# Graph attention on one core: one more add on VectorE joins the two sums of probabilities ahead of the denominator matmuls, with a new order of work

### What does this kernel compute?

```python
Q = einsum('bnd,hde->bhne', x, Wq); K, V likewise     # x: (8, 1024, 128), float32
scores = einsum('bhne,bhme->bhnm', Q, K) / sqrt(32)
scores = where(adj[:, None] > 0, scores, -inf)          # adj: (8, 1024, 1024), int32
heads  = einsum('bhnm,bhme->bhne', softmax(scores), V)
y      = concat(heads) @ Wo.T + bo
out    = layernorm(x + y)
```

### What was edited?

After the last add of a step, VectorE adds `prob_sums[:, 1]` into `prob_sums[:, 0]` (item "join", after score tile 5 of the next step, thus 15 times), and TensorE makes the denominators from that single sum. The very last step keeps its own path. The add on VectorE is that of key tile 6 where it was that of key tile 3. Masked tiles: VectorE writes two a step where it wrote three, ScalarE 13 where it wrote 17, and TensorE therefore 17 where it made 12. TABLE is a new order; the cut below has its items of adds, denominators, projection and first maxima. A branch for masks on GpSimd, which no item used, is gone.

```diff
 TABLE = [
...
-    (8, ("values", 7)), (8, ("drain",)), (8, ("denoms",)), (8, ("turn", "denoms")), (8, ("recip",)),
-    (11, ("add", 1)), (15, ("add", 2)), (21, ("q",)), (21, ("add", 3)), (21, ("v",)), (22, ("k",)),
-    (22, ("divide",)), (22, ("add", 5)), (23, ("add", 6)), (23, ("add", 7)), (24, ("project",)),
+    (5, ("join",)), (7, ("q",)), (9, ("drain",)), (9, ("values", 7)), (9, ("denoms",)), (9, ("turn", "denoms")),
+    (12, ("recip",)), (13, ("add", 1)), (18, ("add", 2)), (21, ("divide",)), (24, ("project",)),
+    (25, ("add", 3)), (26, ("add", 5)), (30, ("add", 6)), (31, ("k",)), (31, ("v",)), (31, ("add", 7)),
...
-BY_VECTOR = (4, 7, 28)
-VECTOR_ADDS = (3,)
-BY_SCALAR = (5, 6, 8, 9, 10, 11, 12, 13, 17, 22, 23, 24, 25, 27, 29, 30, 31)
-EARLY = (5, 6, 8, 11, 13, 17, 24, 31)
-GPSIMD_MASKS = ()
+BY_VECTOR = (5, 25)
+VECTOR_ADDS = (6,)
+BY_SCALAR = (7, 9, 10, 12, 14, 15, 16, 17, 23, 24, 29, 30, 31)
+EARLY = (7, 9, 12, 15, 17, 29, 31)
...
                     else:
-                        pe.wait_ge(sums_added[0], s * ADDS)
-                        pe.wait_ge(sums_added[1], s * ADDS)
+                        pe.wait_ge(sums_joined, s)
+                        summands = [prob_sums[:, 0]]
...
                 if kind == "add" and (s == LAST or item[1] in VECTOR_ADDS):
                     add_group(dve, nc.vector, s, item[1])
+                if kind == "join":
+                    dve.wait_ge(sums_added[0], s * ADDS)
+                    dve.wait_ge(sums_added[1], s * ADDS)
+                    nc.vector.tensor_tensor(prob_sums[:, 0].rearrange("p h n -> p (h n)"),
+                                            prob_sums[:, 0].rearrange("p h n -> p (h n)"),
+                                            prob_sums[:, 1].rearrange("p h n -> p (h n)"), ALU.add).then_inc(sums_joined, 1)
```

More of the change, by code:

```diff
@@ L21 @@
 TABLE = [
[L22 to L31, removed]
@@ L32 @@
-    (23, ("add", 6)), (23, ("low", "k")), (23, ("add", 7)), (23, ("copy", "v")), (24, ("project",)),
-    (25, ("mask", 2, 1)), (26, ("values", 3)), (26, ("max", 2, 0, 0)), (27, ("max", 2, 0, 1)), (27, ("stats",)),
-    (28, ("values", 4)), (28, ("values", 5)), (29, ("max", 2, 0, 2)), (31, ("max", 2, 0, 3)), (31, ("pow",)),
-]
-BY_VECTOR = (4, 7, 28)
-VECTOR_ADDS = (3,)
-BY_SCALAR = (5, 6, 8, 9, 10, 11, 12, 13, 17, 22, 23, 24, 25, 27, 29, 30, 31)
-EARLY = (5, 6, 8, 11, 13, 17, 24, 31)
-GPSIMD_MASKS = ()
+    (0, ("cols", 1, 1)), (0, ("fill", "q", 0)), (1, ("cols", 1, 0)), (2, ("cols", 1, 2)), (2, ("mask", 1, 2)),
@@ new lines @@
+    (2, ("max", 1, 1, 0)), (3, ("fill", "q", 3)), (3, ("fill", "k", 2)), (4, ("fill", "k", 0)), (4, ("max", 1, 1, 1)),
+    (4, ("norm", 2)), (4, ("values", 6)), (5, ("join",)), (6, ("max", 1, 1, 2)), (7, ("q",)), (7, ("copy", "q")),
+    (9, ("drain",)), (9, ("values", 7)), (9, ("low", "q")), (9, ("denoms",)), (9, ("turn", "denoms")),
+    (9, ("mask", 1, 3)), (10, ("max", 1, 1, 3)), (11, ("max", 1, 2, 0)), (11, ("fill", "q", 1)), (12, ("recip",)),
+    (12, ("values", 0)), (12, ("max", 1, 2, 1)), (13, ("max", 1, 2, 2)), (13, ("add", 1)), (14, ("values", 1)),
@@ new lines @@
+    (14, ("max", 1, 2, 3)), (17, ("max", 1, 3, 0)), (17, ("fill", "k", 1)), (18, ("add", 2)), (18, ("fill", "q", 2)),
+    (18, ("max", 1, 3, 1)), (18, ("mask", 2, 0)), (18, ("fill", "k", 3)), (20, ("max", 1, 3, 2)),
+    (21, ("max", 1, 3, 3)), (21, ("divide",)), (22, ("values", 2)), (22, ("shift",)), (22, ("cols", 1, 3)),
+    (23, ("shift_row",)), (23, ("mask", 2, 1)), (23, ("max", 2, 0, 0)), (24, ("project",)), (25, ("stats",)),
+    (25, ("add", 3)), (26, ("add", 5)), (26, ("values", 3)), (26, ("max", 2, 0, 1)), (29, ("max", 2, 0, 2)),
@@ L54, in build_kernel @@
+    (29, ("values", 4)), (30, ("add", 6)), (31, ("k",)), (31, ("values", 5)), (31, ("v",)), (31, ("copy", "v")),
+    (31, ("copy", "k")), (31, ("low", "k")), (31, ("add", 7)), (31, ("pow",)), (31, ("max", 2, 0, 3)),
+]
+BY_VECTOR = (5, 25)
+VECTOR_ADDS = (6,)
+BY_SCALAR = (7, 9, 10, 12, 14, 15, 16, 17, 23, 24, 29, 30, 31)
+EARLY = (7, 9, 12, 15, 17, 29, 31)
 def build_kernel(nc, x, x_cols, adj, wq, wk, wv, wo_t, bo, out):
@@ L255, in build_kernel @@
         drained = sem("drained")
+        sums_joined = sem("sums_joined")
         denoms_ready = sem("denoms_ready")
@@ L282, in stacks_full @@
             eng.wait_ge(stacks_loaded[h], 16 * (STACK_DMAS * b + STACK_DMAS // 2))
-        def by_gpsimd(s, item):
-            return item[2] in GPSIMD_MASKS and s >= 0
         def mask_free(eng, to, c):
@@ L405, in part @@
                     add_group(pool, nc.gpsimd, s, item[1])
[L406 to L411, removed]
                 if item[0] == "norm" and s - item[1] < LAST:
@@ L588, in part @@
                         nc.scalar.copy((q_hi if what == "q" else k_hi)[:], job[slot][:]).then_inc(hi_ready, 1)
-                if kind == "mask" and not by_gpsimd(s, item):
+                if kind == "mask":
                     to, c = s + item[1], item[2]
```

### What does the profiler show before the change?

How to read it: one execution, slowest core, us unless ns; L and a number is a source line. 1 busy time by engine, 2 the same in 40 slices (tenths; PEclk the granted TensorE clock), 3 DMA queues, 4 the chain that set the end, 5 groups by cost and what they waited for, 6 DMA issues and landing times.

```text
span 579.4 us, 9615 instructions
## 1 busy us (share of the span) xinstructions
PE 539.9 (93%) x2824; PEld 267.9 (46%) x2824; DVE 466.4 (81%) x830; ACT 506.8 (87%) x907; POOL 431.4 (74%) x219
## 2 busy tenths in 40 slices
PE   5486799999999999999999999999999999899883
PEld 2233354545454454545544454545454554444331
DVE  1485577998889888989889888988999888888384
ACT  3033699999999999999999999999999999999991
POOL 5400457698896979697997979697988979798924
PEclk9656799999999999999999999999999999999998
DMA  3995686359955997369945997289744995331011
GB/s 138 213 248 132 162 203 164 94 140 231 205 137 112 212 230 187 86 160 257 186 128 115 229 223 182 58 186 259 164 145 115 231 207 137 110 75 39 2 36 37
DMA packets 111491, 89.45 MB, mean 154 GB/s; under 512 B 75984, under 2 KB 93008, under 8 KB 111440
## 3 DMA queue, kind: packets, MB, share of 16 engines
q1 hardware_dynamic: 110576, 87.13, 63.0%
q0 software_dynamic: 576, 1.57, 1.2%
q10 hardware_dynamic: 288, 0.13, 0.1%
HBM read 42.40 MB, written 4.46 MB: 81 GB/s over the span
## 4 chain that ended last, share of the span: by engine, by line
PE 81%; issue 7%; POOL 4%; SPq 3%; ACT 2%; DMA 2%; DVE 1%; ACTq 0%; POOLq 0%; DVEq 0%
PE job L494 22%; PE scores L469 20%; PE heads_acc L479 19%; PE scores L468 7%; PE job L500 5%; PE job L523 4%; SPq L314 2%; PE job L507 2%; PE job L535 2%; POOL prob_sums L328 2%; ACT probs L558 1%; DMA adj_in<-adj 1%; DMA wk_sb<-wk 1%; POOL concat L423 1%; POOL rstd L430 1%
## 5 line engine op out<-in xcount | busy, mean ns | idle before, releaser
L635 DVE CUSTOM_DVE_ANT_0 masked_scores<-job,mask 128x1024 bf16<-128x1024 f32 x256 | 302.7, 1219 | 24.1 <-PE job L494 21.2
L558 ACT ACTIVATE probs<-scores 128x512 f32<-128x512 f32 x512 | 281.8, 601 | 21.7 <-PE scores L469 17.9
L469 PE MATMUL scores<-q_stack,k_stack 97*128 97x512 f32 x512 | 228.0, 497 | 6.5 <-ACT scores L567 4.5
L328 POOL TENSOR_TENSOR prob_sums<-probs 128x2048 f32<-128x2048 f32 x30 | 138.1, 4602 | 104.2 <-ACT probs L558 101.4
L328 POOL TENSOR_TENSOR prob_sums<-prob_sums,probs 128x2048 f32<-128x2048 f32 x45 | 206.8, 4596 | 11.3 <-ACT probs L558 6.3
L494 PE MATMUL job<-k_stack,q_stack 96*128 96x512 f32 x512 | 178.7, 433 | 12.5 <-DMA k_stack<-k_lo 6.5
L567 ACT ACTIVATE scores<-mask_cols 128x512 f32<-128x512 bf16 x272 | 160.8, 616 | 3.3
L494 PEld LDWEIGHTS job<-k_stack,q_stack 96*128 96x128 f32 x512 | 95.2, 200 | 86.4 <-DVE row_max L635 37.4
L479 PE MATMUL heads_acc<-probs,values 128*32 128x512 f32 x1024 | 130.3, 604 | 0.0
L469 PEld LDWEIGHTS scores<-q_stack,k_stack 97*128 97x128 f32 x512 | 99.1, 194 | 66.2 <-ACT probs L558 32.1
L593 ACT ACTIVATE mask<-adj_in,masked 128x1024 bf16<-128x1024 int32 x64 | 73.5, 1150 | 22.8 <-DMA adj_in<-adj 16.6
(11 more groups left out here) (48 smaller groups left out, 282.1 us busy)
## 6 DMA issues: line engine op xcount, KB each, us to landing
adj_in<-adj SPq DMA_DIRECT2D x64, 512.0 KB, 4.3
q_stack<-q_hi SPq DMA_DIRECT2D x64, 128.0 KB, 4.2
k_stack<-k_hi SPq DMA_DIRECT2D x56, 128.0 KB, 2.7
x_t<-x_cols SPq DMA_DIRECT2D x8, 512.0 KB, 3.9
q_stack<-q_lo SPq DMA_DIRECT2D x32, 128.0 KB, 3.8
x_res<-x SPq DMA_DIRECT2D x16, 256.0 KB, 4.0
out<-y_norm SPq DMA_DIRECT2D x16, 256.0 KB, 3.0
k_stack<-k_lo SPq DMA_DIRECT2D x28, 128.0 KB, 3.2
```

What stands on the lines that cost most here:

```text
L328: ops.tensor_tensor(prob_sums[:, i].rearrange("p h n -> p (h n)"), before.rearrange("p h n -> p (h n)"), probs[:, g % RING].rearrange("p h ...
L469: nc.tensor.matmul(bank[:], k_stack[par][:, h, mt * P:mt * P + P], q_stack[par][:, half, h, :], start=False, stop=True, skip_group_check=t ...
L558: nc.scalar.activation(probs[:, (t // H) % RING, t % H, :], scores[(s * TILES + t) % 3][:], ACT.Exp, scale=SCALE).then_inc(probs_ready, 1)
L635: nc.vector.tensor_tensor_reduce(out=masked_scores[:, slot, :], in0=job[slot][:], in1=mask[:, c, :], scale=1.0, scalar=LOWEST, op0=ALU.sub ...
```

### What were the times without the change?

| | before |
|---|---|
| time, median of 3 (lowest to highest) | 582.08 us (581.16 to 584.35) |
| the profiled execution's own time | 581.25 us |
| its span | 579.4 us |
| busy over the span: PE, ACT, DVE, POOL | 93%, 87%, 81%, 74% |
| busy from 244 to 280 us: PE, ACT, DVE, POOL | 36.00, 34.94, 31.27, 31.82 us |
| granted TensorE clock from 244 to 280 us | 1.00 |
| chain that ended last, share by engine | PE 81%, issue 7%, POOL 4%, SP queue 3%, ACT 2%, DMA 2%, DVE 1% |
| score matmuls (L469), busy | 228.0 us in 512 |
| row-maximum reductions (L635), busy | 302.7 us in 256 |
| denominator matmuls (L523), busy | 30.4 us in 256 records |

### What happened to the run time?

The kernel now needs 1.8% more time.

| | before | after |
|---|---|---|
| time, median | 581.62 us | 592.99 us |
| ratio to before, 95% interval | | 1.0183 (1.0139 to 1.0228) |
| span of the profiled execution | 579.4 us | 590.3 us |
| start to the first transpose of denominators | 99.4 us | 95.3 us |
| from there to the 13th | 385.6 us | 398.1 us |

The changed kernel is slower by 1.8%. The 12 steady steps between the first and the 13th transpose lose 12.6 us, 1.05 us each; the start gains 4.1 us and the end loses 2.4 us. One of the 12 steps, 35.1 us long, has a wait of TensorE for the load of the node features in it (1.1 us); the others take 32.5 to 33.9 us where before they took 31.4 to 33.0.

The account below looks back on a forecast made before the run. The prediction took TensorE and ScalarE to bound the steady steps together. From 582 us it added 4 for TensorE's net extra work and took off 8 for gaps closed, giving 578 us, between 568 and 590.

Parts of the forecast that it names:

- That TensorE had gaps for ScalarE to give back: Steady steps: earlier probabilities from ScalarE would remove 0.5 us a step of true TensorE gaps, 8 us in sixteen steps.
- small waits and joints: TensorE's steady steps: its work comes to some 31.2 of 32.3 us, leaving about 1 us a step.
- TensorE's own balance: TensorE per step: 1.2 us more for five masked tiles, 0.95 us less for denominators; net 0.25 us more, 4 us in all.
- That the rest of the order could be left out of the sum: Whole kernel: the forecast summed 582 plus 4 minus 8 us, with no term for regrouped values matmuls.
- VectorE's extra 1.6 us: VectorE per step: an add of 2.25 us more, a masked tile of 0.69 us less, partly falling into its transpose wait.
- The way to the other side: VectorE stands at the new add, row maxima late; TensorE loses 0.6 us a step besides 0.25: 590 us; slower had 0.31.

### Why was the prediction wrong?

Forecast 578 us, between 568 and 590, and faster; measured 593 us and slower by 1.8%.

**That TensorE had gaps for ScalarE to give back** is the step that failed. The sum took 0.5 us a step, 8 us in all, from weight loads that waited 32.1 us for probabilities, on the thought that TensorE and ScalarE bound the steps together and that about 1 us of a step was small waits and joints. In the kernel before, the chain of waits through its steady steps, 99 to 485 us, holds no piece but TensorE's: those waits of weight loads lay under running matmuls. The joints aren't waits for ScalarE either. The matmul behind a group of values or denominator matmuls takes 0.19 us more of the chain than elsewhere, six times a step, and with that TensorE's work, priced by spacing, is some 31.9 of a step's 32.1 us (an estimate), so only some 0.2 us a step could be waits. The 2.4 us a step taken from ScalarE shortened nothing in that chain. ScalarE wasn't far behind: it was busy 97% of the stretch from 244 to 280 us, and with the join put into the order of before, and the denominators two tiles later, its pieces came into the chain. After the change the same waits of weight loads were longer, 38.5 us, because in the new order ScalarE runs out of scores at the end of a step and then has exps, a mask and masked tiles in a row. Even with five mask matmuls a step left out of the changed kernel, ScalarE and VectorE as they were, the time was 584.1 us and not 578.

**TensorE's own balance** was right in sign, for the terms that it had. Five more masked tiles a step at 0.235 us against a denominator group of 0.86 us (taken as 0.95) is 0.3 us more a step. Each side by itself, in the changed kernel: without the five mask matmuls it took 584.1 us, 8 to 9 us less; with the denominators made from two sums again, no join, it took 598.1 us, 5 us more. The masked tiles weigh 19 us and cost half, since waits for VectorE stand close behind once they are gone. The join saves TensorE 13 us by weight; it gave back 8.9 us in the 12 steady steps of the profiled executions and lost 4.2 us of that behind them.

**That the rest of the order could be left out of the sum** was the silent assumption, and it hid the largest term. The new order splits the values matmuls (probabilities times V, one block for each key tile): two pairs of blocks a step that stood together before (1.85 us a pair) stand apart (0.99 us each), with 0.19 us more behind each block. By these rows that is some 0.65 us a step, an estimate, twice the net of masked tiles and denominators. The order also goes with its masked tiles: the new masked tiles in the old order took 633.4 us, the old ones in the new order 670.7 us.

**The main cause of the measured outcome** is that TensorE, which the kernel before kept busy without a gap (380.0 of the 380 us from 100 on), was given more to do. It is still busy 377.3 us of that stretch after the change, so the loss is work and joints far more than waiting. Of the 2.2 us that two steps lose, the rows give ten masked tiles more less two denominator groups, 0.6 us, and four pairs of values blocks split, 1.3 us. Two experiments price parts of it: the five masked tiles a step cost 8 to 9 us of the 11 us, and the join returned 5 us, so some 8 us lie in the new order, by difference, as these parts don't simply add. That the split blocks are most of these 8 us is worked out from the rows and not shown by a run: two runs that put one pair of blocks together again, each in its own place, took 592.7 and 599.6 us, because waits for other engines came up behind. A smaller part is waiting: after the k projection at a step's end the chain leaves TensorE for ScalarE through tiles 0 to 8, and 0.6 to 0.7 us is lost there in two steps. The stretch is in the trace without the join too. What sets it isn't one wait. With the values matmuls of key tile 5 earlier the wait stood at the buffer that k's copy holds; with the k projection itself earlier it stood in the chain of adds, and the kernel took 599.8 us.

**VectorE's extra 1.6 us** did fall into its idle time, as forecast: its wait at the transpose went from 23.0 to 10.4 us, and it waited for GpSimd at the join only at the last two of the 15, 4.5 us together. The way to the other side that the prediction named, VectorE standing at the join and TensorE losing 0.6 us a step besides its 0.25 us, was given as 590 us; its own terms make 582 + 16 x 0.85 = 596 us. That 590 lies close to the measured 593 us is luck, as the mechanism isn't the one that this kernel shows. It is real elsewhere: with the join put into the order of before, TensorE waited for it and the kernel took 599.6 us.

### What carries over to other kernels?

Before crediting relief on an engine that is 97% busy, ask the chain of waits of a steady stretch: if another engine holds all of it, relief here shortens nothing there, and waits of weight loads may be hidden under matmuls. Price a new order from the spacing of starts, as well as from counts: here the same values matmuls cost more once their pairs were split. Work moved to the engine that holds the chain costs up to its weight, while work taken from it returns only what the chains right behind allow (here half, for the masked tiles). In a pipeline with fixed orders and few buffers, a change of who does what and the order are one change: test each part inside the order that it was made for, and read a part tested in the other order only for the wait that it exposes.

### What did the runs show of the hardware?

In these traces GpSimd stands still while VectorE makes the join, which adds two SBUF tensors. In the changed kernel the join starts at 323.84 us:

```profile
323.84 2.29 DVE L647 TENSOR_TENSOR prob_sums<-prob_sums 128x2048 f32<-128x2048 f32 x1
```

GpSimd's small operation on 128x4 elements, 0.20 us without the join in the same order, then takes 2.14 us and ends with it:

```profile
322.93 1.04 POOL L418 TENSOR_TENSOR rstd<-var_eps,minus_half 128x4 f32<-128x4 f32 x1
324.04 2.14 POOL L421 TENSOR_TENSOR offset<-minus_mean,rstd 128x4 f32<-128x4 f32 x1
```

Some operation of GpSimd is 2 us longer in the same way beside every join from the second to the 15th; GpSimd's y_norm group grew from 28.3 to 47.5 us over the run, and without the join it is back at 28.3 us. A 2.3 us join thus also costs GpSimd about 1.8 us a step. Where TensorE has less to do, behind the 13th transpose, GpSimd's adds hold 37.7% of the chain, against 10.0% before, and its rstd 8.3% against 3.3%. The Trainium skill, GPSIMD Engine Reference, Key points, says that GpSimd shares its SBUF interfaces with VectorE and contends with VectorE instructions that have two SBUF inputs; the trace agrees, with these 2 us.

TensorE's values matmuls (four 128x32 weights, 512 columns, eight records) took 0.99 us as a lone block and 1.85 us as two together, and the matmul behind them took 0.19 us more of the chain than elsewhere (0.66 against 0.47 us for a maximum's two records).
